# Splitting the value and query products of the recurrence step, and where the query's product is issued

### What is the reference?

```
f = tanh(x @ w_f)
g = sigmoid(x @ w_i) * silu(x @ w_v)
state = ft * state + gt                      # row after row
q = x @ w_q
readout = silu(q * states)
local = ((x @ w_up) * silu(x @ w_gate)) @ w_down
out = readout @ w_ro + local                 # then x + out, layer norm
```

### What was edited?

Part 1 is split: its value half is issued where both halves stood, its query half after part 2, at the end of the step. Each half now counts up the same semaphore, so ACT waits for 2t + 1 and DVE, ahead of the product of state and query, for 2t + 2. Ahead of the query half PE waits until ACT has read the value half, which lies in the same bank. The amount of arithmetic is unchanged.

```diff
@@ ACT, gates
                 act.activation(igate[:, u], of(a[:, n:]), ACT.Tanh, scale=0.5).then_inc(gates_done, 1)
-                act.wait_ge(vq_ready, t + 1)
+                act.wait_ge(vq_ready, 2 * t + 1)
                 act.activation(value[:, u], of(b[:, 0:n]), ACT.Silu).then_inc(gates_done, 1)
@@ DVE, middle
                     link(dve.tensor_tensor_scan(state[:, u, c, :], forget[:, u, c, :], value[:, u, c, :], init,
                                                 ALU.mult, ALU.add))
+                dve.wait_ge(vq_ready, 2 * t + 2)
                 q = rec_ps[u][1][:, HC * P:].rearrange("p (c n) -> p c n", c=HC)
                 dve.tensor_tensor(zq[:, u], state[:, u], q, ALU.mult).then_inc(z_done, 1)
@@ PE
-            def project(t, u, part):
+            def project(t, u, part, which=range(2)):
 
                 bank = rec_ps[u][part]
-                for m in range(2):
+                for m in which:
@@ PE, step
                 project(t, u, 0)
                 if past(t, 1):
                     mix(t - 1, 1 - u)
-                project(t, u, 1)
+                project(t, u, 1, [0])
                 if before(t, TILES - 1):
                     transpose_x2(t + 1, 1 - u)
                 project(t, u, 2)
+                pe.wait_ge(gates_done, 4 * t + 3)
+                project(t, u, 1, [1])
```

### What did one profiled run look like?

One profiled execution on the slowest core, in us unless ns is written; L12 is line 12 of the kernel. 1 busy time (PEld: TensorE's weight loads), 2 busy tenths in 40 slices (PEclk: granted clock), 3 DMA queues, 4 the chain that ended last, 5 costly groups with the idle time before them and its releaser, 6 DMA issues.

```text
span 814.3 us, 16064 instructions
## 1 busy us (share of the span) xinstructions
PE 768.7 (94%) x4587; PEld 650.1 (80%) x4587; DVE 557.3 (68%) x1423; ACT 397.6 (49%) x898; POOL 272.1 (33%) x357
## 2 busy tenths in 40 slices
PE   8998989999999999999989999899989899999997
PEld 7887867767878788777778999788887778888786
DVE  5323778877768778777746666468867377777666
ACT  1234556655656566566514444313343266666531
POOL 2004436434433333322346665615423400000071
PEclk9999999999999999999999999999999999999999
DMA  7349971000000000009339899777631335555431
GB/s 214 103 110 344 404 284 42 35 28 29 22 22 29 20 22 23 15 20 285 122 107 308 293 360 358 249 276 283 237 109 72 133 85 153 155 155 155 111 98 65
DMA packets 62881, 120.74 MB, mean 148 GB/s; under 512 B 18272, under 2 KB 32864, under 8 KB 62688
## 3 DMA queue, kind: packets, MB, share of 16 engines
q1 hardware_dynamic: 51824, 95.41, 36.1%
q0 software_dynamic: 7680, 21.51, 7.4%
q10 hardware_dynamic: 3312, 3.02, 1.1%
HBM read 76.13 MB, written 43.78 MB: 147 GB/s over the span
## 4 chain that ended last, share of the span: by engine, by line
PE 71%; DVE 9%; issue 8%; POOL 5%; DMA 3%; ACT 3%; SPq 1%; DVEq 0%; ACTq 0%; POOLq 0%
PE scores L1625 9%; PE scores L1627 9%; PE scores L1626 9%; PE scores L1847 6%; PE acc_ps L2029 5%; PE misc_ps L1755 4%; PE misc_ps L1753 4%; PE probsT_ps L1740 4%; PE probsT_ps L1762 3%; PE scores L1857 3%; PE acc_ps L1740 3%; DVE xT_lo L1096 2%; POOL xd_d L777 2%; DVE neg_max L1090 2%; PE probsT_ps L1836 2%
## 5 line engine op out<-in xcount | busy, mean ns | idle before, releaser
L826 ACT ACTIVATE area<-scores,neg_max 128x128 f32<-128x128 f32 (+7 forms) x128 | 95.0, 743 | 87.6 <-DVE neg_max L1090 87.3
L1090 DVE TENSOR_REDUCE neg_max<-scores 128x1 f32<-128x128 f32 (+7 forms) x128 | 95.8, 750 | 22.1 <-PE scores L1712 22.0
L708 POOL DMA_INDIRECT xe_d<-x_rows,send_i x64 | 64.1, 1001 | 55.5 <-ACT x_rows L850 38.5
L738 POOL DMA_INDIRECT ye_d<-area,home_i x64 | 61.4, 959 | 39.2 <-DVE home_i L1297 17.7
L1625 PE MATMUL scores<-kT_hi,weff_hi 128*128 128x512 f32 (+3 forms) x172 | 66.7, 388 | 2.2 <-issue 1.3
L1847 PE MATMUL scores<-area 128*96 128x128 f32 x512 | 66.8, 273 | 1.3 <-DVE area L1262 1.2
L696 POOL CAST weff_hi<-area 128x256 fp32r<-128x256 f32 x42 | 17.1, 406 | 136.5 <-PE scores L1712 88.8
L1627 PE MATMUL scores<-kT_hi,weff_lo 128*128 128x512 f32 (+3 forms) x172 | 61.6, 358 | 0.0
L783 POOL DMA_INDIRECT area<-yd_d,slot x16 | 15.7, 981 | 137.5 <-DMA yd_d<-area 132.9
L1626 PE MATMUL scores<-kT_lo,weff_hi 128*128 128x512 f32 (+3 forms) x172 | 61.5, 358 | 0.0
L1847 PEld LDWEIGHTS scores<-area 128*96 128x96 f32 x512 | 59.0, 163 | 2.7 <-DVE area L1262 1.7
(11 more groups left out here) (288 smaller groups left out, 2032.9 us busy)
## 6 DMA issues: line engine op xcount, KB each, us to landing
area<-w SPq DMA_DIRECT2D x23, 512.0 KB, 4.0
area<-gate_up SPq DMA_DIRECT2D x24, 384.0 KB, 5.0
xe_d<-area SPq DMA_DIRECT2D x8, 1088.0 KB, 11.3
ye_d<-area SPq DMA_DIRECT2D x8, 1024.0 KB, 16.4
area<-w SPq DMA_DIRECT2D x8, 1024.0 KB, 7.9
area<-ye_d SPq DMA_DIRECT2D x15, 512.0 KB, 5.0
area<-xe_d SPq DMA_DIRECT2D x28, 272.0 KB
area<-down SPq DMA_DIRECT2D x24, 192.0 KB, 7.0
```

The costliest lines, as they stand in the source:

```text
L708: pool.indirect_dma_start(xe_d, bass.IndirectOffsetOnAxis(send_i[:, t, k:k + 1], 0), x1_rows[:, t, :], None).then_inc(sent[k % 2] if t < T ...
L826: act.activation(row_of(n)[:, 0:L], score_bank(n)[:, 0:L], ACT.Exp, bias=neg_max[:, n % 4:n % 4 + 1], accum_out=rsum[:, s, k:k + 1]).then_ ...
L1090: dve.tensor_reduce(neg_max[:, n % 4:n % 4 + 1], score_bank(n)[:, 0:(n // HEADS + 1) * P], AX.X, ALU.max, negate=True).then_inc(max_ready, 1)
```

### What were the times without the change?

| what | before |
|---|---|
| time, median of 3 runs (lowest to highest) | 814.21 us (812.84 to 816.98) |
| the profiled execution's own time, and its span | 816.39 us, 814.3 us |
| busy share of the span: PE, DVE, ACT, POOL | 94%, 68%, 49%, 33% |
| recurrence, first to last start of a projection matmul | 538.5 to 599.2 us |
| granted TensorE clock from 538.5 to 601.0 us | 1.00 of full |

### What was predicted before the run?

DVE was taken to set the recurrence step, with PE's order the limit from step 6's transposes on. 3.2 + 0.7 = 3.9 us gave 818.1 us, between 815.6 and 820.2.

### Did it help?

Run time stayed within half a per cent, up by 0.4%.

| what | before | changed |
|---|---|---|
| time, median of 33 runs each (lowest to highest) | 816.26 us (812.84 to 821.94) | 819.82 us (816.45 to 821.93) |
| ratio, with its 95% interval | | 1.004 (1.0028 to 1.0053) |
| span of the profiled execution | 814.3 us | 814.7 us |
| first L1126 of the recurrence to the last (start to start) | 541.53 to 604.77: 63.24 us | 538.91 to 606.22: 67.31 us |
| idle time of PE before the transposes, from 540 to 604 us | 2.9 us in 6 waits | 6.3 us in 6 waits |

The change costs 0.40%, 3.3 us (2.3 to 4.3) on 816.26. The two profiled spans do not show it: they lie 0.4 us apart, while runs of one kernel lie up to 9 us apart. In the changed kernel's execution the recurrence began 2.6 us earlier (538.91 against 541.53), and what follows its last L1126 was about 1 us shorter (208.5 us and not 209.5); the diff touches neither.

The account below looks back on a forecast made before the run.

Parts of the forecast that it names:

- DVE paces the step: Recurrence: DVE is busy nearly throughout the 8.07 us between L1126s and sets the step, though PE is nearly always busy.
- The value's product comes 0.9 us earlier: Recurrence, steady state: value product about 0.9 us earlier, worth nothing, since DVE's recurrence starts only after layer-norm work behind L1126.
- The late query costs 0.54 us in each of steps 0 to 5: Recurrence: query ends near 577.3, DVE wants it at 576.81 and waits about 0.5 us; 6 x 0.54 = 3.2 us.
- At the end PE's order costs 0.7 us: From step 6's transposes to the end, PE's order limits; step 7's product of state and query starts 0.7 us later.
- The way to no slowdown: DVE makes up its wait because later sums overlap less with GpSimd and run shorter; only 0.7 us remains, 814.9 us.
- The sum of 3.9 us to 818.1 us: Whole kernel: 3.2 us from steps 0 to 5 plus 0.7 us at the end, close to the half-per-cent bound.

### Why the time went up, and why the prediction was right

The main cause: the recurrence step is paced by DVE's list, and PE may begin the next tile's transposes only when DVE has normalised that tile (L1126). Whatever stands behind the transposes on PE and is needed by DVE in the same step lies between these two. The change put the query's product there, 0.93 us of matmuls (8 of 32 records that take 3.74 us), with only about 0.4 us of slack. DVE then waited 0.54 to 1.05 us for it in each of the 8 steps (5.8 us idle), and the recurrence took 67.31 us and not 63.24. With the query's product in front of the transposes again, ahead of the value's so that PE need not wait between them, and the split kept, it took 63.47 us, and the whole kernel's time was that of before (ratio 0.9999, 0.9979 to 1.0019).

Point by point:

- DVE paces the step. Right: with PE's list unchanged, moving the local product into DVE's wait took a middle step from 8.60 to 8.24 us.
- The value's product comes 0.9 us earlier, and that is worth nothing in the middle steps. The second half is right, the first is not: in steps 2 to 7 the value gate (ACT's activation of the value) began 8.02 to 8.03 us behind the L1126 before it in both kernels, because the query half of the step before now stands in front of this step's value. The prediction counted on that half in step 7 alone. That an earlier value would not have helped is shown by the kernel with value, PE's wait and query in a row: there the value gate did come 0.4 to 0.8 us earlier in steps 2 to 5, and the gate product on DVE still followed the layer-norm work. In the changed kernel the value was early only in step 1, by 0.16 us, and in step 0, by 0.89 (the gate product on DVE, which uses it, began 0.41 us behind L1126 and not 1.30); there the product of state and query still had to wait 0.93 us for the query.
- The late query costs 0.54 us in each of steps 0 to 5, 3.2 us. Right: the six steps grew by 0.57, 0.57, 0.51, 0.58, 0.51 and 0.58 us, 3.32 in all. The size was in part luck. The prediction's own working gives 577.25 less 576.81, 0.44 us; it says about 0.5 and sums with 0.54, the length of PE's wait. What makes up the difference is the time from the end of the query's matmuls to the start of the product, about 0.10 us in step 4 (an estimate: the first 24 of the 40 records from 574.05 end near 576.83, and the product starts at 576.93). In step 0 DVE waited 0.93 us and the step grew by 0.57 all the same, since the scans had ended earlier. PE's wait is also not 0.54 us in each step of the kernel before, but none in step 0, 0.21 in step 1 and 0.39 in step 6; the sum does not use that.
- At the end PE's order costs 0.7 us. Right: 0.75 us more from the last normalised tile to tile 7's result. The query of step 6 now stands in front of step 7's products, and step 7's own comes last, behind part 2; DVE waited 0.86 us for it.
- The way to no slowdown, that DVE's later sums would run shorter with less of GpSimd's work beside them, did not come about. DVE's three sums behind the local product took 1.96 us in step 4, as before.
- The sum of 3.9 us to 818.1 us. The trace has 4.07 us; the whole kernel grew by 3.3 us, with an interval of 2.3 to 4.3 that holds both. The measured median, 819.82 us, is higher than 818.1 mainly because the kernel before, over the same 33 runs, had 816.26 us and not the 814.21 from which the sum started. So the median lies in the range only 0.4 us below its upper end. The growth of 0.40% lies within half a per cent, which had 0.49 against 0.48 for slower: a call that could have gone either way, as the interval reaches 0.53%. The prediction could not separate 0.4 from 0.5%, and one profiled span against the other (0.4 us apart) could not have shown it at all.

What the prediction did not see is the price of the split where both halves stay together. The two halves share a bank of PSUM, the memory that PE writes its products to, and the kernel lets PE write the query only when ACT has read the value. At the end of the step that wait costs nothing: part 2 and the query ran in one piece. With the query directly behind the value, PE idled 0.47 us in each of the 8 steps and the recurrence took 64.81 us, 1.57 over before. The Trainium skill, in "PSUM — Partial Sum Buffer", section "PSUM bank collisions raise a hardware error", asks for guarding PSUM by bank and not by address, and no kernel here let PE write one half while ACT could read the other; so no run here shows what would happen.

### What carries over to other kernels?

In a loop over engines, find the signal that the pacing engine sends in the middle of its step, and count the work between that signal and the last thing the pacing engine needs back in the same step; anything that does not depend on the signal belongs ahead of it, in the idle time of the other engine. Work moved behind it costs its length less the slack (here 0.93 less some 0.4 us, per step), even though the total amount of work is the same. It was no help to let the other operand be late: with the query directly behind the transposes and part 2 last, a middle step took 8.66 us and not 8.60. It helped in part to let the pacing engine do other work in its wait: 8.24 us. Work moved to the end of a step also stands in front of the next step, so look whether the early half really comes earlier: here it did not, beyond steps 0 and 1. And a result made available earlier is worth nothing unless the trace shows its consumer waiting for it.

### What did the runs show of the hardware?

A scan on DVE (L1366) took 1.38 us beside a GpSimd operation and 0.48 without one. In step 0 of the changed kernel the early value lets the scans start while GpSimd adds gathered expert outputs (L749):

```profile
539.32 0.42 DVE L1363 SCALAR_TENSOR_TENSOR area<-area 128x256 f32<-128x256 f32 x1
...
539.40 1.47 POOL L749 TENSOR_TENSOR area<-area 128x512 f32<-128x512 f32 x1 [0.53 <-DVE area L1126]
...
539.78 1.90 DVE L1366 TENSOR_TENSOR_SCAN area<-area,init 128x128 f32<-128x128 f32 x2
```

The same stretch in the kernel before:

```profile
542.03 1.27 POOL L749 TENSOR_TENSOR area<-area 128x512 f32<-128x512 f32 x1 [0.53 <-DVE area L1126]
...
542.83 0.74 DVE L1363 SCALAR_TENSOR_TENSOR area<-area 128x256 f32<-128x256 f32 x1 [0.88 <-ACT area L907]
...
543.61 1.00 DVE L1366 TENSOR_TENSOR_SCAN area<-area,init 128x128 f32<-128x128 f32 x2
```

The two scans took 1.90 us and not 1.00, the first of them 1.38, and GpSimd's addition (L749) 1.47 and not 1.27; before, it was the gate product (L1363) that took 0.74 us where it takes 0.42 undisturbed. In both, the operation that began while L749 ran ended 0.3 us after it (541.16 against 540.87, and 543.57 against 543.30). The order of the starts matters: the gate product of the changed kernel began 0.08 us ahead of L749 and took 0.42 us. Not every overlap costs: L1118, batch-norm statistics on DVE with one input, overlapped L749 in step 4 of both kernels, and neither was longer than in the other steps (0.42 and 1.27 us). By the Trainium skill, "SBUF — State Buffer", section "Who interferes with whom", a DVE instruction with two SBUF inputs and a GpSimd instruction that reads SBUF contend for a shared read port (SBUF is the on-chip memory that holds these operands). The rows agree in direction, and no run here separated the port from other causes.

The granted clock can differ between executions of the same stretch. In the kernel with the local product first it averaged 0.64 over the first 4.7 us of projections, so PE ran part of them at 1.2 GHz and not at 2.4; in the changed kernel it stayed at 1.00. PE had been busy for 7.51 of the 9.9 us before the drop, and for 7.67 of the 9.9 us before the same place in the changed kernel. The kernel before had been busy for less there, 7.40 of 9.9 us, and stayed at 1.00. Nor do PE's waits tell them apart: the two longest in the 12 us ahead of the drop were 1.76 and 1.31 us, while the kernel with the query directly behind the transposes had one of 1.79 and one of 1.07 us and then ran 24 records in 2.94 us, as the changed kernel did. What decided it is open.
